# Cross-attention with a quantized feed-forward layer: eight resident slots for the logit operands, weights on GpSimd's queue, maxima written straight from PSUM

## What was changed

q_t and k_t get eight slots, one for each group, and loads no longer wait for pass B to free a slot. Room is made by placing the rope's scratch (rot, rot_b, parts) in the part of w_raw that the last three quarters of w2 will fill; those are loaded once all parts are stored. The weight loads move from SyncE's queue to GpSimd's. ScalarE writes the maxima of every group to the four heads' rows of q_t; neg_rows, its DMA and its semaphores go.

```diff
-SLOTS = 4
+SLOTS = GROUPS
...
-        rot = sb("rot", [P, 2, SPAN])
-        rot_b = sb("rot_b", [P, 2, SPAN])
-        parts = sb("parts", [P, 2, PARTS, SPAN], BF16)
...
+        roped = Room(w_raw[:, 1, W_LOADS[1][1]:])
+        rot = roped.take(3, SPAN)
+        rot_b = roped.take(2, SPAN)
+        parts = roped.take(2 * PARTS * SPAN // 2).bitcast(BF16).rearrange("p (u r t) -> p u r t", u=2, r=PARTS)
+        rot_of = [rot[:, (0, 1, 0, 2)[c], :] for c in range(CH)]
...
                 def load_keys(g):
-                    if g >= SLOTS:
-                        sp.wait_ge(b_done, KT * (g - SLOTS + 1))
                     sp.wait_ge(k_stored[g // 2], 16)
...
-                def spread_max(g):
-                    sp.wait_ge(neg_copied, g + 1)
-                    sp.dma_start(q_t[ROWS:ROWS + MROWS, g % SLOTS, :, :],
-                                 neg_rows[ROWS:ROWS + MROWS, g % 2, :].unsqueeze(1).broadcast_to([MROWS, GH, QUERIES])).then_inc(neg_landed[g], 16)
...
                 load_group(0)
                 load_group(1)
-                store_parts(1)
-                load_w(0, 3)
-                load_group(2)
-                store_parts(2)
-                load_w(0, 4)
-                load_group(3)
-                spread_max(1)
-                for c in range(2):
-                    load_w(1, c)
+                for c in range(1, CH - 1):
+                    store_parts(c)
+                    load_group(2 * c)
+                    load_group(2 * c + 1)
+                store_parts(CH - 1)
+                load_group(GROUPS - 2)
+                load_group(GROUPS - 1)
                 for g in range(1, GROUPS):
-                    if g < GROUPS - 3:
-                        load_keys(g + 3)
-                    if 3 <= g < GROUPS - 3:
-                        load_queries(g + 3)
-                    if g < GROUPS - 1:
-                        spread_max(g + 1)
-                    if g < 3:
-                        load_queries(g + 3)
-                    if g == 1:
-                        store_parts(3)
                     if g <= GROUPS - PAIRED:
                         store_out(g - 1)
-                    if g + 2 < len(W_LOADS[1]):
-                        load_w(1, g + 1)
...
                     elif kt == 0:
-                        pe.wait_ge(neg_landed[g], 16)
+                        pe.wait_ge(neg_copied, g + 1)
...
-                    if g == 0:
-                        act.activation(q_t[ROWS:ROWS + MROWS, 0, :, :], rows.unsqueeze(1).broadcast_to([MROWS, GH, QUERIES]), ACT.Copy).then_inc(neg_copied, 1)
-                    else:
-                        if g >= 3:
-                            act.wait_ge(neg_landed[g - 2], 16)
-                        act.activation(neg_rows[ROWS:ROWS + MROWS, g % 2, :], rows, ACT.Copy).then_inc(neg_copied, 1)
+                    act.activation(q_t[ROWS:ROWS + MROWS, g, :, :], rows.unsqueeze(1).broadcast_to([MROWS, GH, QUERIES]), ACT.Copy).then_inc(neg_copied, 1)
...
+                def load_w(m, c):
+                    if (m, c) == (1, 1):
+                        for chunk in range(CH):
+                            pool.wait_ge(k_stored[chunk], 16)
+                            pool.wait_ge(q_stored[chunk], 16)
+                    cols = slice(W_LOADS[m][c], W_LOADS[m][c + 1])
+                    pool.dma_start(w_raw[:, m, cols], A["w"][:, m, cols]).then_inc(w_landed[m][c], 16)
...
                 for n in range(QT):
                     inverse_root(n)
+                for c in range(2):
+                    load_w(0, c)
...
                     add(c)
                     rest(c)
                     low(c)
+                    if c == 1:
+                        for piece in range(2, len(W_LOADS[0]) - 1):
+                            load_w(0, piece)
+                    if c == 2:
+                        load_w(1, 0)
+                for piece in range(1, len(W_LOADS[1]) - 1):
+                    load_w(1, piece)
                 for m in range(2):
                     for c in range(SUM_PIECES):
                         round_piece(m, c)
```

More of the change, by code:

```diff
@@ L132, in build @@
         neg_parts = sb("neg_parts", [P, GROUPS, QT, GH, 2], BF16)
-        neg_rows = sb("neg_rows", [P, 2, QUERIES], BF16)
         o_sb = sb("o_sb", [P, 2, QUERIES])
@@ L167, in build @@
         trig = table_room.take(2, TILES, 8)
-        rot_of = [rot[:, c % 2, :] for c in range(CH - 1)] + [Room(wout[:, :, :].rearrange("p c d -> p (c d)")).take(SPAN)]
+        roped = Room(w_raw[:, 1, W_LOADS[1][1]:])
[3 more added lines that the diff above has]
+        rot_of = [rot[:, (0, 1, 0, 2)[c], :] for c in range(CH)]
         late = Room(w_raw[:, :, :].rearrange("p m c -> p (m c)"))
@@ L228, in build @@
         neg_high, neg_ready, neg_turned, neg_copied = sem("neg_high"), sem("neg_ready"), sem("neg_turned"), sem("neg_copied")
-        neg_landed = [None] + [sem(f"neg_landed{g}") for g in range(1, GROUPS)]
         b_done, exp_done, pv_done, o_copied = sem("b_done"), sem("exp_done"), sem("pv_done"), sem("o_copied")
@@ L312, in load_out @@
                         sp.dma_start(to[:, c, :], out_dram[c, :, e, :, :]).then_inc(o_landed[c], 16)
-                def load_w(m, c):
-                    cols = slice(W_LOADS[m][c], W_LOADS[m][c + 1])
-                    sp.dma_start(w_raw[:, m, cols], A["w"][:, m, cols]).then_inc(w_landed[m][c], 16)
                 sp.dma_start(pos, A["pos"]).then_inc(pos_landed, 16)
@@ L324, in _ @@
                 sp.dma_start(wv, A["wv"]).then_inc(wv_landed, 16)
-                for c in range(2):
-                    load_w(0, c)
                 sp.wait_ge(first_selector, 1)
@@ L336, in _ @@
                 store_queries(0, q_stored[0])
-                load_w(0, 2)
                 load_group(0)
                 load_group(1)
-                store_parts(1)
-                load_w(0, 3)
-                load_group(2)
-                store_parts(2)
-                load_w(0, 4)
-                load_group(3)
-                spread_max(1)
-                for c in range(2):
-                    load_w(1, c)
-                for g in range(1, GROUPS):
-                    if g < GROUPS - 3:
-                        load_keys(g + 3)
-                    if 3 <= g < GROUPS - 3:
-                        load_queries(g + 3)
-                    if g < GROUPS - 1:
-                        spread_max(g + 1)
-                    if g < 3:
-                        load_queries(g + 3)
-                    if g == 1:
-                        store_parts(3)
+                for c in range(1, CH - 1):
[5 more added lines that the diff above has]
+                load_group(GROUPS - 1)
+                for g in range(1, GROUPS):
                     if g <= GROUPS - PAIRED:
                         store_out(g - 1)
-                    if g + 2 < len(W_LOADS[1]):
-                        load_w(1, g + 1)
                     if g == GROUPS - 5:
```

## What the kernel has to compute

```
q = layernorm(x) @ Wq ; k, v = split(ctx @ Wkv)          # 32 heads of 16
q, k = axial_rope(q, pos), axial_rope(k, pos)
attn = softmax(q k^T / 4) v
x = x + attn @ Wout + bout
h = gelu(bit_linear(rms_norm(layernorm(x), gamma), w1))   # 512 -> 2048
x = x + bit_linear(h, w2)                                 # 2048 -> 512
# bit_linear: rows of x rounded to int8 by their maximum, w to -1, 0, 1 by mean(|w|)
```

## The kernel as it stood

| | |
|---|---|
| time, median of 3 runs | 155.53 us (155.24 to 157.42) |
| the profiled execution's span, slowest core | 154.8 us (cores 143.4 to 154.8) |
| busy share of the span | TensorE 79%, VectorE 70%, ScalarE 59%, GpSimd 44% |
| chain that ended last, by engine | VectorE 32%, TensorE 27%, DMA 25%, SyncE's queue 8% |
| DMA share of the chain: q_t from q_parts_dram; q_t from neg_rows | 12.3%; 4.7% |
| exponent of 128x1024; sum of one weight piece; a maximum of 128x512 | 1.02 us; 1.05 us; 0.69 us |
| copy of the maxima on ScalarE: group 0; other groups | 1.02 us; 0.38 us |
| from issue to landing: 1 MB of weights; 384 KB of key parts stored | 9.4 us; 5.3 us |
| mean granted TensorE clock, slowest core | 0.887 |

### Profiler output for the unedited kernel

How to read it: one execution, slowest core, us unless ns; L and a number is a source line. 1 busy time by engine, 2 the same in 40 slices (tenths; PEclk the granted TensorE clock), 3 DMA queues, 4 the chain that set the end, 5 groups by cost and what they waited for, 6 DMA issues and landing times.

```text
span 154.8 us, 2109 instructions; the slowest of 8 cores (143.4 to 154.8 us)
## 1 busy us (share of the span) xinstructions
PE 121.7 (79%) x707; PEld 58.1 (38%) x707; DVE 107.7 (70%) x211; ACT 91.3 (59%) x132; POOL 68.5 (44%) x78
## 2 busy tenths in 40 slices
PE   6956999409968799918948996299799959798991
PEld 2514866305634314403413442135345324333450
DVE  3448999405598877823663989336999999899921
ACT  3853245950139695952943989046589791787540
POOL 4018207670044440079998003200899974208810
PEclk9999999955696859985796999858999999999998
DMA  3899985989629939969778336811112000000011
GB/s 39 240 305 313 288 272 115 214 176 252 154 82 210 281 100 305 304 219 251 154 237 226 139 115 166 291 41 60 52 38 68 4 0 2 0 0 2 0 68 68
DMA packets 10459, 22.64 MB, mean 146 GB/s; under 512 B 1368, under 2 KB 6200, under 8 KB 9424
## 3 DMA queue, kind: packets, MB, share of 16 engines
q1 hardware_dynamic: 10448, 22.51, 51.4%
HBM read 18.62 MB, written 3.67 MB: 144 GB/s over the span
## 4 chain that ended last, share of the span: by engine, by line
DVE 32%; PE 27%; DMA 25%; SPq 8%; issue 4%; ACT 1%; POOL 1%; ACTq 0%
DMA q_t<-q_parts_dram 12%; PE ps_a L450 8%; DVE neg_max L930 6%; DMA x_in<-in_x 5%; PE ps_o L501 5%; DMA q_t<-neg_rows 5%; SPq L288 4%; PE ps_b L485 4%; DVE sums_t L972 3%; DVE rot_b L901 3%; DMA k_parts_dram<-parts 3%; DVE tern L963 3%; PE ps_a L588 2%; PE ps_b L404 2%; SPq L280 2%
## 5 line engine op out<-in xcount | busy, mean ns | idle before, releaser
L930 DVE TENSOR_REDUCE neg_max<-ps_a 128x1 f32<-128x512 f32 x64 | 41.5, 685 | 31.0 <-PE ps_a L450 30.9
L759 ACT ACTIVATE weights<-ps_b 128x1024 f32<-128x1024 f32 x32 | 32.5, 1022 | 11.3 <-PE ps_b L485 10.8
L450 PE MATMUL ps_a<-k_t,q_t 96*128 96x512 bf16 x64 | 25.6, 471 | 12.1 <-DMA q_t<-q_parts_dram 10.9
L485 PE MATMUL ps_b<-q_t,k_t 104*128 104x256 bf16 x128 | 22.6, 308 | 7.2 <-DMA q_t<-neg_rows 6.5
L1147 POOL TENSOR_SCALAR w_raw<-w_raw,w_scale 128x1024 f32<-128x1024 f32 x16 | 18.9, 1179 | 20.7 <-DVE w_scale L956 20.7
L501 PE MATMUL ps_o<-weights,v 128*32 128x256 f32 x256 | 23.2, 438 | 0.1
L485 PEld LDWEIGHTS ps_b<-q_t,k_t 104*128 104x128 bf16 x128 | 12.6, 110 | 19.7 <-issue 8.2
L1157 POOL TENSOR_SCALAR tern<-w_raw 128x1024 bf16<-128x1024 f32 x16 | 16.9, 1055 | 1.8 <-POOL w_raw L1147 0.7
L450 PEld LDWEIGHTS ps_a<-k_t,q_t 96*128 96x128 bf16 x64 | 6.1, 108 | 24.6 <-DMA q_t<-q_parts_dram 11.9
L404 PE MATMUL ps_b<-tern 128*128 128x256 f32 x32 | 9.7, 442 | 0.0
L501 PEld LDWEIGHTS ps_o<-weights,v 128*32 128x32 f32 x256 | 6.2, 116 | 7.5 <-issue 5.6
(11 more groups left out here) (148 smaller groups left out, 190.0 us busy)
## 6 DMA issues: line engine op xcount, KB each, us to landing
w_raw<-in_w SPq DMA_DIRECT2D x7, 1024.0 KB, 9.4
k_parts_dram<-parts SPq DMA_DIRECT2D x4, 384.0 KB, 5.3
k_t<-k_parts_dram SPq DMA_DIRECT2D x8, 192.0 KB
tern<-in_wq SPq DMA_DIRECT2D x1, 1024.0 KB, 10.6
w_raw<-in_w SPq DMA_DIRECT2D x2, 512.0 KB, 7.5
k_t<-k_parts_dram SPq DMA_DIRECT2D x8, 128.0 KB
q_parts_dram<-parts SPq DMA_DIRECT2D x4, 192.0 KB, 4.9
q_t<-q_parts_dram SPq DMA_DIRECT2D x8, 96.0 KB
```

Source lines behind the costliest of these rows:

```text
L450: pe.matmul(ps_a[k % 2][:, :], q_t[0:ROWS, g % SLOTS, h, bass.ts(t, P)], k_t[0:ROWS, g % SLOTS, h, :], start=True, stop=True).then_inc(a_d ...
L485: mm = pe.matmul(ps_b[k % 2][:, bass.ts(h, QUERIES)], k_t[0:ROWS + MROWS, g % SLOTS, h, bass.ts(kt, P)], q_t[0:ROWS + MROWS, g % SLOTS, h, ...
L759: act.activation(weights[:, kt, :], ps_b[kt % 2][:, :], ACT.Exp, scale=SCALE).then_inc(exp_done, 1)
L930: dve.tensor_reduce(neg_max[:, g, n:n + 1], ps_a[k % 2][:, :], AX.X, ALU.max, negate=True).then_inc(a_taken, 1)
```

## Expected

From group 1 to group 4 late-starting transfers were taken to bound the kernel, not engine work or DMA volume. About 9.7 us off, perhaps 1 or 2 more from the clock, about 1 back: 145.5 us, between 140 and 151.

## On the chip

Change in run time: +9.0%.

| | before | after |
|---|---|---|
| time, median | 156.47 us (155.24 to 158.24, 4 runs) | 168.55 us (167.97 to 171.54, 4 runs) |
| ratio to before, 95% interval | | 1.0897 (1.0808 to 1.0986) |
| span of the slowest core, core 7 in both | 154.8 us | 169.8 us |
| output copy of group 0 starts at | 61.00 us | 70.88 us |
| from there to the copy of group 4 | 42.8 us | 48.5 us |

The changed kernel is 9% slower.

A forecast was written before the change was run, and what follows sets the result against it.

The forecast's parts named there:

- the old waits: Groups 1 to 4: late q_t refills (6.27 us) and maxima spread (7.31 us); without them about 9.7 us come off.
- the waits for refills and maxima: In the attention, q_t refills stand behind stores of another group's maxima; eight slots and direct copies were to remove both.
- a group without waits: Attention group waiting for no transfer: 7.64 us plus 0.64 for the longer maxima copy; four take 33.1 us.
- The stretch behind group 4: Later groups and the second network: claimed to keep their length, since VectorE's and ScalarE's work there is the same.
- The price of the heavier traffic at the beginning: Around the first groups: heavier traffic may take about 1 us of the gain back.
- the strongest way to the other side: Second-layer weights load only after last parts are stored; if queues slow transfers to twice, sums stall, kernel ends near 159 us.
- the 1 or 2 us that a clock without gaps was to give: TensorE's clock no longer falling in the gaps may give another 1 or 2 us.

## Afterwards

### Why the prediction was wrong

The forecast was 145.5 us, 10 us faster; measured were 168.55 us, a ratio of 1.0897 (1.0808 to 1.0986).

**The main cause is the place of the first output store in SyncE's queue.** The forecast took the old waits off groups 1 to 4, from 42.8 to 33.1 us, and put no new wait in their place. That step failed: the four groups took 48.5 us. The change issues the loads of all eight groups first and the output stores after them. The loads of groups 6 and 7 wait for the last parts of the rope to be stored, so the store of output 0 is issued at 86.5 us, 15 us after its data was there, and lands at 101.6 us; ScalarE may copy output 2 only then, since two buffers hold the outputs. It waited 7.2 us for it on the slowest core, 6.8 to 9.7 on the eight. Moving just the stores of outputs 0 and 1 ahead of the loads of groups 6 and 7, in the otherwise changed kernel, took that wait away on every core and brought the ratio from 1.0897 to 1.0244 (1.0181 to 1.0307). The prediction did not look at what else stood in the queue that it saw being cleared.

**That the waits for refills and maxima go, and that a group without waits then takes about 8.3 us, was right.** The forecast was 33.1 us for four groups. After the change, groups 1 to 4 took 48.5 us, of which 8.8 us were a wait for weights and 7.2 us one for the output store; the other 32.6 us are close to the forecast (31.3 on the mean of the eight cores). The sum agrees better than its parts: groups 1 and 4 took 7.2 and 7.8 us instead of 11.4 and 12.5, but group 3, which had neither wait, took 10.0 where it had taken 7.64. The stretch behind group 4 kept its length, as forecast: 50.4 us after 51.0.

**The price of the heavier traffic at the beginning, 1 us, was mis-sized: it is 9.9 us on the slowest core and 5.8 on the mean of the eight.** The output copy of group 0, ScalarE's copy of its result out of PSUM, came at 70.88 instead of 61.00 us. With the weights back on SyncE's queue it came at 61.31. In the changed kernel 2 MB of first-layer weights leave GpSimd's queue at 30.6 us, while the loads of groups 0 and 1 are in flight, and the 384 KB of key parts stored at 36.2 us take 13.0 us, against 5.6 with the weights in SyncE's queue. The same move alone, in the kernel before, made it 3.4% slower (1.0341, 1.0183 to 1.0500), with 13.2 us for that store. The Trainium skill, "DMA: Bandwidth & Descriptors", section "Issuing engines are not separate DMA queues", says that DMAs from several engines run on the same 16 DMA engines and interleave, and that issuing on more engines only saves the sequencer's time; the trace agrees (13.0 against 5.6 us), and here the second queue also gave up the order in which the bytes had been asked for. In the whole change, however, this term did not set the end: with the first layer's later pieces issued later from the same queue, the output copy of group 0 came at 61.29 us (61.3 on the mean of the eight cores, against 66.0), but the output copy of group 4 only 1.7 us earlier on that mean, and the ratio was still 1.0848 (1.0767 to 1.0928).

**The gate was named as the strongest way to the other side, but priced too low.** The gate is the wait of the second layer's weights: the rope's scratch lies in their room, so three quarters of them load only after the last parts are stored. The forecast had these weights land at about 71 us, "just as" ScalarE reaches them. They landed at 89.3 us. The last parts were made at 67.2 us rather than 56.7, for the late beginning; their store waited until 73.5 us in the queue, behind the loads of groups 4 and 5, which wait for the store before; it took until 80.4 us, and the first gated megabyte 8.9 more. The chain of store, load, store in one queue was not in the sum.

**The two waits hide each other.** ScalarE meets the wait for the gated weights and the wait for the output store one after the other, and whichever ends last sets the time. With the weights on SyncE's queue, taking the gate away removed a wait of 9.5 us for weights, and the wait for the output store grew from 4.9 to 13.6 us; output copy 2 started at 93.9 us instead of 93.8, and the ratio was 1.0514 (1.0374 to 1.0654) against 1.0625 (1.0518 to 1.0733). Only after the stores had been moved ahead did the gate show a price of its own: a wait of 9.5 us before the first gated sum with it and one of 4.05 us without it, 159.66 against 153.86 us (medians of one job).

**What the idea was worth.** With the weights on SyncE's queue, no gate and early stores the kernel took 0.9879 (0.9803 to 0.9956) of the time before, not the forecast 0.94: four groups took 36.8 us on the slowest core, of which 6.3 us were two waits for weights in the crowded queue. The forecast had also measured its gain from 42.8 us, read on the slowest core alone. On the eight cores of that page the four groups take 36.2 to 43.1 us, 40.1 on the mean, and with all three repairs 36.3 to 39.1, 37.9 on the mean: a gain of 2.2 us, near the 1.2% that was measured. Taking two of those three repairs and keeping the gate left it slower than before (159.66 against 155.34 us). How much the direct copies alone bring is open: in the kernel before they measured 1.0133 (0.9996 to 1.0271). No run shows the 1 or 2 us that a clock without gaps was to give: in the fastest execution of the changed kernel the granted clock was 0.866 to 0.891 on the eight cores, against 0.887 to 0.940 in the page before.

### What to carry to other kernels

When a change clears a queue for one kind of transfer, list everything that still stands in it in program order, and for each entry what it waits for: a store that frees a buffer must not stand behind a load that waits for something later. Where several waits follow each other on one engine, a run that removes one of them and moves nothing has not shown that it is free; look for the wait that has grown by the same time. Before a stretch of the slowest core goes into a sum, read the same stretch on the other cores: here 42.8 us on one were 40.1 on the mean of eight. A second queue brought no time here, and it took away the order that a single one had enforced.

### What was not expected of the hardware

A store of 128 KB took 1.7 us from issue to landing when little else was in flight and 15.1 us behind the loads of two groups, with three megabytes of weights from GpSimd's queue beside it (the changed kernel). The Trainium skill, "DMA: Bandwidth & Descriptors", section "Queues, rings and completion order", says that each DMA engine takes the descriptors of one ring in order and goes round between the rings that have work; the factor of nine agrees with that. The runs show the two shares in part: in the kernel without the gate and with the weights on GpSimd's queue the three megabytes had landed by 80 us, and a store issued at 91.1 us behind the loads of two groups alone took 5.9 us. With all weights on SyncE's queue, the three megabytes ahead of the store, it took 15.1 us again, so the queue that the weights came from made no difference to it. The second unexpected thing is how little the queue's choice mattered once something later decided: with the gate kept and the output stores ahead, the weights on GpSimd's queue gave 158.89 us and on SyncE's 159.66.
